# A gated delta-rule layer and a feed-forward on one core: GpSimd's solve pieces dealt across periods, and a down projection that waits tile by tile

### What does this kernel compute?

```python
w = weights[conditions]                              # one 32 x 32 matrix for each of 128 rows
h = einsum('bct,bcd->bdt', x, w)                     # x: 128 x 32 x 256
# attention: 16 key heads, 32 value heads, head width 128
qkv = silu(causal_conv4(h @ W_qkv.T)); z = h @ W_z.T
q, k = l2norm(q), l2norm(k)                          # each shared by two value heads
beta, decay = sigmoid(h @ W_b.T), exp(-exp(A_log) * softplus(h @ W_a.T + dt_bias))
def step(state, inp):                                # scan over the 32 tokens of a row
    state = state * d_t
    delta = (v_t - k_t @ state) * b_t
    state = state + outer(k_t, delta)
    return state, q_t @ state
y = o * silu(z)
y = y * rsqrt(mean(y * y) + 1e-6) * norm_w
x = x + y @ W_out.T
# feed-forward, on x passed through a linear layer with low-rank adapters
h = x @ W.T + (x @ A[idx].T) @ Bm[idx].T * scal[idx]
hidden = fwht(silu(h @ W1.T) * (h @ W3.T))           # width 1024, Walsh-Hadamard transform
x = x + hidden @ W2.T
```

### What does the change do?

The pieces of all solves are dealt by one list made ahead (`deal`). The pieces of head `i + 2` may start from step 11 of period `i`, when those before are done, and a step without query and key halves is given 4,900 ns of pieces, not 6,200. The exponential of the decays follows two steps behind the mask that it needs, and SyncE loads the next head's products once the solve before has passed its decays. In the feed-forward, `down` waits for the low half of each tile of the hidden layer before that tile's matmuls of the first quad, not for all eight at once; the order of matmuls is unchanged. The first chunk's copy, its transposes, splits and adapters are issued between the last step's operations, and the eight Hadamard matmuls are spread among them on TensorE and ScalarE; VectorE's adapter mask moves ahead of the last addition.

```diff
@@ -204,6 +204,51 @@
 
         split_below = {0: FIRST_SPLIT}
 
+        SLOT_NS, BARE_SLOT_NS, SPLIT_NS, POW_NS = 6200, 4900, 750, 3000
+        DECAYED = 1 + N_POW + 2 + 2 + 2
+        PRODS_SLOT = 11
+        HALF_NS = (2200, 1250)
+        PIECE_NS = ([750] + [POW_NS] * N_POW + [HALF_NS[h] * 3 // 5 for h in range(2)] + [HALF_NS[h] for h in (0, 1, 0, 1)]
+                    + [750] + [HALF_NS[h] for h in range(2)] + [500 + 7 * r * (T - r) for r in range(T - 1, 0, -1)]
+                    + [HALF_NS[h] for h in range(2)])
+        SUBTRACT, MASK = len(PIECE_NS), len(PIECE_NS) + 1
+
+        def pieces_of(kk):
+
+            own = [(kk, n, ns) for n, ns in enumerate(PIECE_NS)]
+            return own + ([(kk, SUBTRACT, 3000), (kk, MASK, 1900)] if kk + 1 < NKH else [])
+
+        def quarters_in(i, j):
+
+            return {13: (0,), 14: (1, 2), 15: (3,)}.get(j, ()) if i < NKH - 1 else ()
+
+        def half_in(i, j):
+
+            return i < NKH - 3 or (i == NKH - 3 and j < 2 * (NCH - AHEAD))
+
+        def deal():
+
+            dealt, exps, waiting = {}, {(0, EXP_SLOT): 1}, pieces_of(1)
+            for s in range(NKH * NU):
+                i, j = s // NU, s % NU
+                if j == PRODS_SLOT and i + 2 < NKH:
+                    waiting = waiting + pieces_of(i + 2)
+                room = (SLOT_NS if half_in(i, j) else BARE_SLOT_NS) - SPLIT_NS * len(quarters_in(i, j))
+                if i < NKH - 3 and j in (6, 7):
+                    room -= SPLIT_NS
+                mine = []
+                while waiting and (room >= waiting[0][2] // 2 or (j == NU - 1 and waiting[0][0] == i + 1)):
+                    kk, n, ns = waiting[0]
+                    waiting = waiting[1:]
+                    room -= ns
+                    mine = mine + [(kk, n)]
+                    if n == MASK:
+                        exps[((s + 2) // NU, (s + 2) % NU)] = kk + 1
+                dealt[i, j] = mine
+            return dealt, exps
+
+        dealt, exps = deal()
+
         def periods():
 
             for i in range(NKH):
@@ -369,10 +414,12 @@
                     load_decays(i + 2)
                 if i + 4 < NKH:
                     load_qk(i + 4)
+                if i + 2 < NKH:
+                    products((i + 2) * NCH)
+                    sp.wait_ge(solve_chain, 1 + (i + 1) * N_PARTS + DECAYED)
+                    load_prods(i + 2)
                 store_mix(i + 1)
                 if i + 2 < NKH:
-                    products((i + 2) * NCH)
-                    load_prods(i + 2)
                     load_betas(i + 2)
                 load_mix_parts(i + 1)
 
...
@@ -594,34 +638,24 @@
             def period(i, n_qk, n_before):
 
                 first, last = isinstance(i, int) and i == 0, isinstance(i, int) and i == NKH - 1
-                parts, splits_ = [], []
-                if not last:
-                    parts = solve_parts(i + 1, i * N_PARTS + (1 + N_PARTS))
-                    if not (isinstance(i, int) and i == NKH - 2):
-                        parts += [(lambda: subtract_decays(i + 2), 3000), (lambda: mask_decays(i + 2), 1900)]
-                else:
-                    splits_ = list(splits)
+                splits_ = list(splits) if last else []
                 for j in range(NU):
                     if not (first and j == 0):
                         rstd_of(i * NU + (j - 1), (j - 1) % 2)
-                    room = SLOT_NS
-                    if n_qk == NCH:
-                        if j in (6, 7):
-                            qk_rest_half(i + 3, j - 6)
-                            room -= SPLIT_NS
-                    if not last:
-                        for a in {13: (0,), 14: (1, 2), 15: (3,)}.get(j, ()):
-                            vz_rest_quarter(i + 1, a)
-                            room -= SPLIT_NS
-                    while parts and room >= parts[0][1] // 2:
-                        piece, n = parts.pop(0)
-                        piece()
-                        room -= n
+                    if n_qk == NCH and j in (6, 7):
+                        qk_rest_half(i + 3, j - 6)
+                    for a in quarters_in(i, j):
+                        vz_rest_quarter(i + 1, a)
+                    for kk, n in dealt[i, j]:
+                        if n == SUBTRACT:
+                            subtract_decays(kk + 1)
+                        elif n == MASK:
+                            mask_decays(kk + 1)
+                        else:
+                            solving[kk][n]()
                     if j > NU // 2 and splits_:
                         for _ in range(2 if len(splits_) > NU - 1 - j else 1):
                             splits_.pop(0)()
-                for piece, _ in parts:
-                    piece()
                 for piece in splits_:
                     piece()
 
@@ -653,13 +687,16 @@
 
             splits = ([lambda n=n: w13_high(n) for n in range(2 * KH)] + [lambda n=n: w13_low(n) for n in range(2 * KH)]
                       + [lora_highs, lora_lows])
+            solving = {kk: solve_parts(kk, kk * N_PARTS + 1) for kk in range(1, NKH)}
             run_periods(pool, period)
-            rstd_of(NKH * NU - 1, 1)
-
-            pool.wait_ge(acc_done, NKH * NU + 1)
 
             def x1_chunk(c):
                 pool.tensor_copy(x1c, acc[:, bass.ds(c * QC, QC), :]).then_inc(x1_copy, 1)
+
+            pool.wait_ge(acc_done, (NKH - 1) * NU + NV + 1)
+            x1_chunk(0)
+            rstd_of(NKH * NU - 1, 1)
+            pool.wait_ge(acc_done, NKH * NU + 1)
 
             def hid_rest(c):
                 for m in range(FT):
@@ -872,12 +908,9 @@
             v_proj(0, 0, 0)
             stage1_end(2 * NCH, AHEAD)
             run_periods(pe, period)
-            sums_of(NKH * NU - 1)
-            out_proj(NKH * NU - 1, 1, 1)
-
-
-            pe.wait_ge(ld_ffn, 16 * 10)
-            for j in range(FT):
+
+            def hadamard(j):
+
                 if j >= 2:
                     pe.wait_ge(had_ev, j - 1)
                 pe.matmul((psA, psB)[j % 2][:, 0:HID], hads, w2_in[:, j, :], start=True, stop=True).then_inc(had_mm, 1)
@@ -891,14 +924,18 @@
                         n += 1
                 return mm
 
-            def turn_x1(c, first):
+            def turn_x1_half(k):
+
+                for q in range(QC):
+                    mm = pe.transpose((psT, psO)[k][:, q * P:(q + 1) * P], x1c[:, q, k * P:(k + 1) * P], ident[:, :])
+                mm.then_inc(x1_tr, 1)
+
+            def turn_x1(c):
                 pe.wait_ge(x1_copy, c + 1)
-                for k, ps in ((0, psT), (1, psO)):
-                    if not first:
-                        pe.wait_ge(xa_f, c) if k == 0 else pe.wait_ge(x1_low, c * KH)
-                    for q in range(QC):
-                        mm = pe.transpose(ps[:, q * P:(q + 1) * P], x1c[:, q, k * P:(k + 1) * P], ident[:, :])
-                    mm.then_inc(x1_tr, 1)
+                pe.wait_ge(xa_f, c)
+                turn_x1_half(0)
+                pe.wait_ge(x1_low, c * KH)
+                turn_x1_half(1)
 
             def adapters_in(c):
                 pe.wait_ge(lora_low, 1)
@@ -932,19 +969,33 @@
             def down(c, quads):
                 if quads[0] == 0:
                     pe.wait_ge(w2_ready, 2)
-                    pe.wait_ge(hid_low, c * FT + FT)
                     pe.wait_ge(ff_add, c + 1)
                 for q in quads:
-                    mm = three_of(psWv[:, q, :], [[h[:, m, q * P:(q + 1) * P] for h in hidh] for m in range(FT)],
-                                  [[h[:, m, :] for h in w2h] for m in range(FT)])
+                    for m in range(FT):
+                        if q == 0:
+                            pe.wait_ge(hid_low, c * FT + (m + 1))
+                        mm = three_of(psWv[:, q, :], [[h[:, m, q * P:(q + 1) * P] for h in hidh]], [[h[:, m, :] for h in w2h]],
+                                      m == 0, m == FT - 1)
                 if quads[-1] == QC - 1:
                     mm.then_inc(ff_mm, 1)
 
-            turn_x1(0, True)
+            pe.wait_ge(x1_copy, 1)
+            turn_x1_half(0)
+            sums_of(NKH * NU - 1)
+            pe.wait_ge(ld_ffn, 16 * 10)
+            hadamard(0)
+            hadamard(1)
+            pe.wait_ge(y_low, NKH * NU + 1)
+            turn_x1_half(1)
+            out_proj(NKH * NU - 1, 1, 1)
+            hadamard(2)
+            hadamard(3)
             adapters_in(0)
+            for j in range(4, FT):
+                hadamard(j)
             h_out(0, True)
             with pe.Fori(0, NCH - 1) as c:
-                turn_x1(c + 1, False)
+                turn_x1(c + 1)
                 up_and_lin(c)
                 adapters_in(c + 1)
                 down(c, (0, 1))
@@ -1167,11 +1218,10 @@
                         mean_square(s - 1, 1 - v)
                     if done and done[1] == 1:
                         rows_out(done[0], (EARLY - 1 + c) % 2, False)
-                    if not last:
```

(73 more changed lines are left out.)

### What does the profiler show before the change?

One profiled execution on the slowest core, in us unless ns is written; L12 is line 12 of the kernel. 1 busy time (PEld: TensorE's weight loads), 2 busy tenths in 40 slices (PEclk: granted clock), 3 DMA queues, 4 the chain that ended last, 5 costly groups with the idle time before them and its releaser, 6 DMA issues.

```text
span 2529.7 us, 71196 instructions
## 1 busy us (share of the span) xinstructions
PE 2409.2 (95%) x29120; PEld 2052.8 (81%) x29120; DVE 1943.2 (77%) x3293; ACT 1417.0 (56%) x2772; POOL 1826.6 (72%) x1824
## 2 busy tenths in 40 slices
PE   6759999999999999999999999999998889899998
PEld 5537888888888888888888888888887778688887
DVE  5667888888888888888888888888887678632221
ACT  5735666666666666666666666666664444323231
POOL 2687888888888888888888888888888962322232
PEclk9879999999999999999999999999999999999999
DMA  4211212121212121212121212121212011000000
GB/s 126 58 46 48 61 28 64 25 64 25 63 25 64 25 61 28 63 26 63 26 63 26 63 26 62 27 62 27 55 30 54 15 35 62 1 9 17 8 17 17
DMA packets 238867, 105.03 MB, mean 42 GB/s; under 512 B 218080, under 2 KB 227040, under 8 KB 234080
## 3 DMA queue, kind: packets, MB, share of 16 engines
q1 hardware_dynamic: 170832, 83.13, 12.7%
q10 hardware_dynamic: 67584, 17.05, 2.9%
q0 software_dynamic: 144, 0.52, 0.1%
HBM read 61.08 MB, written 39.58 MB: 40 GB/s over the span
## 4 chain that ended last, share of the span: by engine, by line
PE 69%; POOL 11%; issue 10%; DVE 5%; ACT 3%; DMA 1%; SPq 0%; POOLq 0%; ACTq 0%; DVEq 0%
PE psW L813 12%; PE psA L688 12%; PE psB L688 12%; PE psS L688 11%; PE psO L803 9%; PE psT L784 4%; POOL mixbuf L667 3%; PE psR L794 3%; POOL solve L237 2%; PE psR L736 2%; POOL step_tmp L235 2%; DVE conv L1289 2%; PE psR L742 1%; POOL rstd L576 1%; PE psW L890 1%
## 5 line engine op out<-in xcount | busy, mean ns | idle before, releaser
L1320 DVE SCALAR_TENSOR_TENSOR acc<-psW,rstd,acc 128x256 f32<-128x256 f32 x1024 | 424.6, 478 | 183.1 <-POOL rstd L576 107.1
L1289 DVE SCALAR_TENSOR_TENSOR conv<-psA,taps_v,conv 128x496 f32<-128x496 f32 (+2 forms) x768 | 549.4, 715 | 18.8 <-ACT conv L1067 0.7
L1289 DVE SCALAR_TENSOR_TENSOR conv_half<-psS,taps_qk,conv_half 128x496 f32<-128x496 f32 (+2 forms) x648 | 463.3, 715 | 15.2
L237 POOL TENSOR_TENSOR solve<-solve,step_tmp 128x62 f32<-128x62 f32 (+17 forms) x496 | 442.5, 892 | 38.9
L576 POOL TENSOR_TENSOR rstd<-ms,half 128x4 f32<-128x4 f32 x256 | 258.0, 1008 | 263.5 <-ACT ms L1102 263.4
L235 POOL TENSOR_TENSOR step_tmp<-solve 128x62 f32<-128x62 f32 (+17 forms) x496 | 408.9, 824 | 29.4
L813 PE MATMUL psW<-wo_hi,y_halves 128*128 128x256 f32 x2048 | 399.1, 293 | 4.3 <-DVE acc L1320 1.9
L803 PE MATMUL psO<-mixbuf,vtok 128*128 128x128 f32 x2048 | 298.5, 289 | 44.3 <-DMA mixbuf<-mix_d 24.2
L813 PEld LDWEIGHTS psW<-wo_hi,y_halves 128*128 128x128 f32 x2048 | 315.6, 190 | 7.6 <-DVE wo_lo L1336 5.6
L803 PEld LDWEIGHTS psO<-mixbuf,vtok 128*128 128x128 f32 x2048 | 250.2, 193 | 50.7 <-DMA mixbuf<-mix_d 24.6
L813 PE MATMUL psW<-wo_lo,y_halves 128*128 128x256 f32 x1024 | 289.1, 282 | 0.0
(11 more groups left out here) (262 smaller groups left out, 5594.0 us busy)
## 6 DMA issues: line engine op xcount, KB each, us to landing
prods_d<-rows ACTq DMA_DIRECT2D x128, 130.0 KB, 2.9
solve<-prods_d SPq DMA_DIRECT2D x16, 1040.0 KB, 7.3
mix_d<-solve SPq DMA_DIRECT2D x16, 1024.0 KB, 4.8
mixbuf<-mix_d SPq DMA_DIRECT2D x128, 112.0 KB, 3.4
wvz_in<-in_w_vz SPq DMA_DIRECT2D x16, 516.0 KB, 5.0
wqk_in<-in_w_qk SPq DMA_DIRECT2D x16, 260.0 KB, 2.7
acc<-in_x SPq DMA_DIRECT2D x8, 512.0 KB, 6.6
wo_in<-in_w_o SPq DMA_DIRECT2D x16, 256.0 KB, 5.2
```

Source lines behind the costliest of these rows:

```text
L237: lambda: eng.tensor_tensor(rows_, rows_, tmp, ALU.subtract))
L1289: return dve.scalar_tensor_tensor(d, s, w[:, TAPS - 1 - j:TAPS - j], d, ALU.mult, ALU.add)
L1320: last = dve.scalar_tensor_tensor(acc[:, quad + q, :], psWv[:, q, :], rstd[:, par, q:q + 1], acc[:, quad + q, :], ALU.mult, ALU.add)
```

### How fast was the old version?

| | before |
|---|---|
| median of 3 runs | 2531.83 us (2530.38 to 2533.01) |
| the profiled execution's own time | 2531.5 us |
| its span in the profile | 2529.7 us |
| TensorE matmul busy | 2409.2 us (95%) |
| VectorE busy | 1943.2 us (77%) |
| GpSimd busy | 1826.6 us (72%) |
| ScalarE busy | 1417.0 us (56%) |

### Faster or slower?

Faster: a run takes 1.8% less time than it did.

The changed kernel took 2484.89 us (median of 4 runs, 2483.34 to 2486.62) against 2531.18 us for the kernel before beside it: 46.3 us less, a ratio of 0.9817 (95% interval 0.9805 to 0.9829). The profiled execution is the fastest of the four, 2483.34 us with a span of 2481.5 us.

What follows compares the result with a forecast made beforehand. TensorE was taken as the limit over most of the span, with gains only in three places where it waits: 21, 7 and 11.5 us, summing to 39.5 us. Forecast 2492 us, between 2481 and 2509.

Steps and rivals of the forecast that it cites:

- GpSimd sets the pace of the short steps: Periods 13 and 14: 19.6 us of TensorE idle time and some 5 us of lowered clock; 21 of the 25 recovered.
- The pieces move into long steps and the portions shrink: Periods 13 and 14: part of their solves moves into the period before; short steps get 4.9 instead of 6.2 us.
- The way to the other side: Long periods: products land after step 11, 13 periods lose 4 us each, giving 2544 us; slower by over 0.2%: chance 0.05.
- The hand-over gives 7 us: 2175 to 2195 us: earlier transposing and Hadamard matmuls between adapter steps recover 7 us of idle time and lowered clock.
- The down projection's waits: Feed-forward: seven waits on GpSimd's last low half, 10.2 us, and one of 2.9 us; waiting per tile removes 11.5 of 13.1.
- the caution on the first term: Periods 13 and 14: solve steps cost slightly more than their deal entry, so a few us stay: 21 of 25 taken.

### Why was the prediction right?

**Main cause.** Of the 46.3 us gained (2531.2 to 2484.9 us) 22.8 come from GpSimd's new deal alone: the kernel before with nothing but the deal changed took 2508.9 us. It works in periods 13 and 14, whose steps had run out of query and key halves, and which took 118.1 and 115.6 us before and take 110.0 and 98.7 us now. There the addition that ends a step on VectorE waited for `rstd`, the scale that GpSimd computes, which stood behind solve pieces on GpSimd (29.2 us of waiting in 120 us, 0.9 us with the deal alone). The new deal moved 25.4 us of GpSimd's work out of these two periods, and TensorE's idle time in them fell from 20.4 to 1.2 us. The rest is the down projection's wait, 16.0 us from the last step to the end when it alone was put back (by medians 13.3), and the hand-over between the last head and the feed-forward, 7.5 us by the same measure.

**Point by point.**

- *GpSimd sets the pace of the short steps, and 25 us can be had there.* Right, and all of it came: 8.1 + 16.9 = 25.0 us. The forecast took 21, for a remainder of GpSimd overrunning its steps; none was left, since 14 of the 16 steps of the second period take 6.1 us.
- *The pieces move into long steps and the portions shrink; both do it.* Right, and it takes both. The two periods took 233.7 us before. With pieces kept to their own period and 4.9 us portions they took 241.8 us, 8 more: the rest of the solve, its store and its load made the last steps of the periods 9 and 22 us longer than the others. With pieces running on and 6.2 us portions they took 222.4 us, under half of the gain. With both, 208.7.
- *The way to the other side: the next head's products land late and GpSimd holds up the long periods.* It did not happen: periods 3 to 12 take 126.2 to 126.4 us, 0.4 us each less than before. But the long periods did lose time to running on, 5.8 us in periods 1 and 2 (4.2 us in another execution), by another engine: the decays' exponential travels with the pieces. While the pieces gain their lead, it passes steps in which ScalarE has the rows of products to copy out as well. With the exponential moved to the odd steps the kernel took 2477.8 us beside 2481.6 for the change as it is, and the two periods 253.5 instead of 257.5 us. The forecast had no term for it, nor for the 4.2 us that periods 3 to 12 gained; with both, and with 1.3 us lost in period 0, the deal came out at 22.2 us, and that this is near the 21 is luck.
- *The hand-over gives 7 us.* Right: from the last step to the first up projection 23.6 us became 14.7, 8.9 less, at a granted clock of 0.86 before and 1.00 now. But with the deal alone the old hand-over, unchanged, took 22.2 us, so 1.4 of the 8.9 us are not the new order's (why the old one was slower in the trace before stays open). With the deal in both and one wait in both, the end took 356.7 us with the old hand-over and 349.2 with the new one: 7.5 us.
- *The down projection's waits cost 13.1 us, of which 11.5 go.* This is the term that was mis-sized: 16.0 us went. A listed wait of 1.45 us cost 1.72 us by the pitch of the chunks (41.59 to 39.87 us), 7 x 1.72 = 12.0 us. The last chunk gave the other 4: its wait of 2.89 us shrank to 0.35, and behind the long wait groups of three matmuls had taken 0.64 us instead of 0.36, with a granted clock of 0.83 over the 10 us around them, that is partly at the lower of TensorE's two levels, 1.2 and 2.4 GHz. The prediction priced the waits by their listed idle time alone.

The sum of the terms, 39.5 us, was 6.8 us short of the medians' difference, 4.5 of it by this last term; the caution on the first term and the loss in periods 1 and 2 nearly cancel. The measured 2484.9 us lie 3.9 us above the lower end of the stated range.

The Trainium skill, in "Perfetto Trace Analysis", section "Optimization Strategy", says that the most contended engine may change in the course of a kernel. This trace agrees: GpSimd is busy 72% of the whole span before the change, but 164.9 of 180 us where it set the pace, more than TensorE's 160.4 us there.

### What carries over to other kernels?

When an engine that works ahead is dealt its pieces by period, size them by the period that has the least room, and let pieces run on from periods that have more: a smaller portion without running on only moves the work into one serial lump before the deadline. What travels with the pieces on other engines (here one exponential with its table loads) may need a step of its own choosing. A wait for all tiles ahead of a loop over tiles is worth splitting, and its price is read from the pitch of the loop rather than from the listed idle time.

### What did the runs show of the hardware?

- A wait in front of a matmul chain cost more than its listed length: 1.72 us of pitch for 1.45 us of listed idle time. From the start of the last matmul ahead of the wait to the start of the first one behind it was 1.85 us, against 0.23 us without a wait, while the profile lists 0.40 us of busy time for that last matmul; and the first matmul behind the wait took 0.22 us to the next one instead of 0.12. Together that is the 1.72 us.
- After 2.9 us of idle time in a stretch that was full before, TensorE ran at little more than half speed for some 3 us, in groups of 0.64 instead of 0.36 us (granted clock 0.59 from 2512 to 2515 us); after waits of 1.45 us it did not (1.00 from 2212 to 2242 us).
- Each change of ScalarE's function table took 1.28 us, twice for one exponential of 1.58 us, and the next operation began 0.02 us later. The Trainium skill, in "ScalarE: Activation LUTs", section "What ACT_TABLE_LOAD costs", gives 1283 ns for the load, which agrees, and a drain of some 1380 ns besides, which these rows don't show.
- Two executions of the changed kernel reached the last step at 2148.4 and 2146.5 us, and its median differed by 3.3 us between two sets of runs (2484.9 and 2481.6 us), while the stretch from the last step to the end took 333.1 to 333.2 us in five traces. So a part worth 16 us by the trace showed as 13.3 in one difference of medians.
